# A one-core transformer block with routed experts: the second routing's counting products moved into the fourth conv batch, the attention start freed of a constant tile, the last shared-expert pieces spread over the statistics and the second routing

## The chip, the cores and the metric

The kernel runs on one core of one Trainium2 chip. The metric is device time in microseconds (us) of one execution. TensorE is written PE, its weight loads PEld, VectorE DVE, ScalarE ACT, GpSimd POOL; SP (SyncE) only issues transfers here. Each engine runs its own instruction list in order and waits on semaphores that other engines or transfers raise.

## The reference, cut to what matters

```
xn = layernorm(x)                            # x: 4 x 1024 x 128, so 4096 tokens
attn: conv1 (512 channels, 5 taps) -> gelu -> conv2 -> +xn -> layernorm
      4 layers of linear attention, per batch of 1024 tokens:
        q = gelu(h Wq + bq) + 0.21 ; k = gelu(h Wk + bk) + 0.21 ; v = h Wv + bv
        z  = 1 / (q . mean(k) + 1e-6)
        kv = rope(k)^T v / n ; out = rope(q) kv * z ; h = layernorm(out + h)
      f = gelu(h W1 + b1) W2 + b2 ; layernorm(f + h)
moe:  shared = (silu(xn sg) * (xn su)) sd
      scores = sigmoid(xn gate) + bias ; best 4 of 8 groups, then top 6 of 64 experts
      routed = sum over the 6 experts of weight * (silu(xn eg) * (xn eu)) ed
out = x + attn(xn) + shared + routed
```

## The kernel before, in words

Everything is float32 except the 0/1 table of picked experts, which is bf16. The 4096 tokens are four batches of 1024, and a batch is eight tiles of 128 tokens. The order on every engine is written out by hand; there is no planner.

**Front part.** DVE normalises x. PE turns the tokens feature-major and computes the gate logits. PE then runs four conv batches (the loop over `b`, lines 1263 to 1276), each eight `conv1` products with a gelu on ACT behind each, and then `conv2`. Between conv batch 1 and conv batch 2 PE runs the shared expert, `shared()`: eight pieces of 512 tokens. For each piece PE does an up product, ACT a silu, DVE `shared_gated(j)`, PE `shared_down(j)` and DVE `shared_sum(j)`, which adds the piece to x.

**Routing.** Tokens go in two parts of 2048. `route(p)` on DVE (lines 591 to 698) picks six experts per token, and gives out `pick_ready` when the picked table is there. PE's `count(p)` sums that table over the tokens of a tile into PSUM banks 4 and 7. DVE scans the counts, PE's `place_in_run(p)` gives each token its place among the tokens of its tile, and DVE works out a row address for each token and expert (`addr_ready`). Banks 4 and 7 are also those of the shared expert's down products and of the odd conv batches' turned output. So `count(1)` waits for the last `shared_sum`, and `conv_turn(3)` waits until DVE has read what `place_in_run(1)` left.

**Scatter.** POOL waits for `addr_ready` of part 0 and copies token rows to DRAM in expert order by indirect transfers: 96 for part 0 and then 96 for part 1, in rounds of eight (line 491), with a wait at each round for the transfers of an earlier round of the same group (`scattered`). Later it fetches the experts' results back in the same way (line 505), part 0 and then part 1.

**Conv statistics.** DVE's `conv_copy(b)` and `conv_stats(b)` take a conv batch's output and its moments; `conv_scale()` turns the moments of two batches into scales by three Newton steps. ACT's `normalized(n)` applies them (`xh_ready`), PE's `back(n)` turns the result feature-major. `conv_stats(2)` waits for `xh_ready` of two, that is for `normalized(1)`.

**Attention, first part.** `attention(0, 4)` is the first layer, four steps n = 0 to 3. The denominators add a product with the tile `shift_m`, which holds 0.21 everywhere (line 1340). That tile lies in the region `w`, which the conv's intermediate `h1` uses before. DVE fills it at line 858, after the last `conv_scale()`, and gives `shift_ready`. PE waits for `shift_ready` at line 1432, ahead of the whole attention.

**SP's queue.** SP issues in this order: the loads of the front, the fills and conv loads; `load_tile_experts(0)`; the rope table; then, after `c2_ps` says that all eight halves of conv2 are done, the attention weights `wqkv` and `bv` and the two feed-forward weights; then `load_tile_experts(1)` (a small write of the second part's expert numbers to DRAM, a wait until it has landed, and a read back); then the 8 MB of expert weights (lines 421 and 422). After that it waits for part 0's scatters and for three and a bit attention steps (`kvden_ps` of 4), and starts the expert rows.

**Experts.** 80 chunks of 512 rows, 40 per part. `pipeline` (PE's call is line 1482) overlaps four stages: at step s PE does `rows_T(s+1)`, `gate_up(s)`, `gated_T(s-1)`, `down(s-2)`. SP loads a chunk's rows (line 429) and stores its results (line 433), loads being four buffers ahead. Before it loads chunk 40, the first of part 1, SP calls `scatters_done(1)`, which waits until all of POOL's 192 scatters have landed; the store of chunk 33 and everything after stand behind that wait. Then come attention steps 4 to 15, the feed-forward part and the output, where DVE's `add_routed` (line 909) waits for POOL's fetched rows.

Of the kernel before, what the change touches and what calls it, by code (L numbers as in the profile page):

```python
# [25 lines left out]
ALU = mybir.AluOpType  # L26
# [7 lines left out]
BT = N // P  # L34
# [49 lines left out]
def block_kernel(nc, a, out):  # L84
    consts_at, consts_n = const_table()
    with ExitStack() as ctx:
# [424 lines left out]
        def _(dve):  # L511
# [78 lines left out]

            def route(p):

                dve.wait_ge(sig_ready, XCHUNKS // 4 * (p + 1))
                sc = scores[p][:, :, 0:E]
                dve.tensor_tensor(sc, sc, gbias.unsqueeze(1).broadcast_to([P, TP, E]), ALU.add)
                dve.drain()
                dve.tensor_reduce(gs[:, :, 0:G], sc.rearrange("p t (g e) -> p t g e", e=EG), AX.X, ALU.max)
                dve.drain()

# [9 lines left out]
                dve.drain()  # L609
                sce = sc.rearrange("p t (g e) -> p t g e", e=EG)  # L610
# [4 lines left out]
                dve.drain()  # L615
                dve.memset(top8[:, :, K:], BIG)
# [207 lines left out]
            def shared_gated(j):  # L824
                dve.wait_ge(shs_ready, j + 1)
                if j >= 2:
                    dve.wait_ge(shd_ps, j - 1)
                dve.tensor_tensor(shh[j % 2], shs[j % 2], bank[2 + j % 2][:, :], ALU.mult).then_inc(shh_ready, 1)

            def shared_sum(j):  # L830
                dve.wait_ge(shd_ps, j + 1)
                dst = x_tm[:, j * CT:(j + 1) * CT, :].rearrange("p t f -> p (t f)")
                dve.tensor_tensor(dst, dst, bank[DOWN_BANKS[j % 2]][:, :], ALU.add).then_inc(shd_read, 1)

# [6 lines left out]
            shared_gated(1)  # L841
            shared_sum(0)
            conv_stats(1)
            shared_gated(2)
            shared_sum(1)
# [12 lines left out]
            dve.memset(shift_m, SHIFT)  # L858
            dve.drain().then_inc(shift_ready, 1)
# [274 lines left out]
        def _(pe):  # L1134
# [128 lines left out]
            for b in range(B):  # L1263
# [13 lines left out]
            count(1)  # L1277
# [286 lines left out]
```

## Time and profile before

| what | value |
|---|---|
| median of 3 runs | 740.2 us (738.6 to 740.54) |
| the profiled execution's own time | 736.39 us |
| its span (first to last instruction) | 734.6 us |
| mean granted PE clock | 0.97 |
| busy: PE, PEld, DVE, ACT, POOL | 641.1, 512.2, 513.6, 366.0, 492.9 us |
| by engine on the chain that ended last | PE 79%, DVE 10%, ACT 6% |

Busy is the time in which an engine executed something; a row of the timeline gives start, duration, engine, source line, operation and how many were merged, with the idle time before it and what ended that in brackets. A row of the waits gives who waited for whom, us in total, how many times, and the longest. The granted clock is a share of PE's full 2.4 GHz.

### The profile page before, as it was taken

The page shows a single profiled execution, that of the slowest core. Times are in us where ns is not written, and L with a number is a line of the kernel's source. Part 1 is how long each engine was busy: PE and PEld are TensorE (multiplying, and loading weights), DVE is VectorE, ACT ScalarE, POOL GpSimd, SP SyncE. Part 2 cuts the span into 40 slices and gives each one's busy share as a digit, 9 for nine tenths or more (in the row PEclk, how much of TensorE's full clock was granted, in tenths as well). Part 3 has the DMA queues.
Part 4 walks back from the last instruction along what each step waited for, and adds up shares of the span by engine and source line. Part 5 has one row for each costly group of instructions (what it writes and reads, how often), then busy time and mean ns, then how long its engine had stood idle before and what let it go on. Part 6 is the DMA issues. An engine that isn't in the chain of part 4 may idle for free.

```text
span 734.6 us, 15721 instructions
## 1 busy us (share of the span) xinstructions
PE 641.1 (87%) x4568; PEld 512.2 (70%) x4569; DVE 513.6 (70%) x1806; ACT 366.0 (50%) x749; POOL 492.9 (67%) x417
## 2 busy tenths in 40 slices
PE   0799878717999699999999996999999999998991
PEld 0743443215778699999999995777777777765771
DVE  5999669482677666666666664577778787846676
ACT  0653235412666455555555553565666555576330
POOL 1140677775777777771588888888878888888700
PEclk9999999957999999999999999999999999999997
DMA  9999999776113388887799984322213232233312
GB/s 302 192 140 404 156 354 357 245 296 262 51 49 109 122 267 269 263 266 235 244 255 251 249 213 95 38 34 36 44 45 37 34 37 37 34 37 37 38 38 78
DMA packets 71769, 114.68 MB, mean 156 GB/s; under 512 B 10658, under 2 KB 42660, under 8 KB 68772
## 3 DMA queue, kind: packets, MB, share of 16 engines
q1 hardware_dynamic: 41508, 88.76, 39.9%
q0 software_dynamic: 30208, 25.29, 18.5%
q8 instruction: 25, 0.41, 0.2%
q14 instruction: 28, 0.23, 0.1%
HBM read 55.02 MB, written 58.98 MB: 155 GB/s over the span
## 4 chain that ended last, share of the span: by engine, by line
PE 79%; DVE 10%; ACT 6%; issue 2%; DVEq 2%; DMA 1%; SPq 0%; ACTq 0%
PE bank L1473 10%; PE bank L1454 10%; PE bank L1314 8%; PE bank L1297 6%; PE bank L1446 5%; PE bank L1366 4%; PE bank L1149 4%; PE bank L1376 4%; PE bank L1367 4%; PE bank L1388 3%; PE bank L1207 3%; PE bank L1462 2%; PE bank L1179 2%; PE bank L1352 2%; PE bank L1169 2%
## 5 line engine op out<-in xcount | busy, mean ns | idle before, releaser
L505 POOL DMA_INDIRECT xn_r<-rows_out,addr x192 | 284.8, 1483 | 77.6 <-issue 58.2
L491 POOL DMA_INDIRECT rows_in<-xn_r,addr x192 | 190.4, 991 | 57.9 <-issue 51.2
L1454 PE MATMUL bank<-arena,u 128*128 x640 | 85.2, 276 | 0.3 <-ACT u L1106 0.3
L1473 PE MATMUL bank<-arena,u 128*128 x640 | 85.5, 277 | 0.0
L1473 PEld LDWEIGHTS bank<-arena,u 128*128 128x128 f32 x640 | 78.6, 194 | 0.3 <-issue 0.2
L1454 PEld LDWEIGHTS bank<-arena,u 128*128 128x128 f32 x640 | 78.3, 193 | 0.6 <-issue 0.6
L1106 ACT ACTIVATE u<-bank 128x512 f32<-128x512 f32 x80 | 47.7, 597 | 59.7 <-PE bank L1446 59.6
L870 DVE TENSOR_TENSOR u<-u,bank 128x256 f32<-128x256 f32 x80 | 33.6, 420 | 58.7 <-ACT u L1114 56.0
L1314 PE MATMUL bank<-u 128*128 128x130 f32 x512 | 64.3, 287 | 8.6 <-DVE u L775 8.6
L1314 PEld LDWEIGHTS bank<-u 128*128 128x128 f32 x512 | 62.7, 202 | 9.1 <-DVE u L775 9.1
L1297 PE MATMUL bank<-h_fm,w 128*128 128x512 f32 x128 | 62.6, 612 | 1.4 <-ACT u L1011 1.4
L942 ACT ACTIVATE u<-u,nmr,rstd_r 128x128 f32<-128x128 f32 x160 | 63.5, 482 | 0.3 <-issue 0.3
L895 DVE TENSOR_TENSOR u<-bank,row_w 128x512 f32<-128x512 f32 x80 | 55.3, 692 | 2.6 <-PE bank L1473 1.8
L1366 PE MATMUL bank<-w,u 128*128 128x128 f32 x256 | 51.1, 281 | 5.9 <-ACT w L1043 5.9
L1367 PE MATMUL bank<-w,u 128*128 128x128 f32 x256 | 49.5, 275 | 0.0
L1446 PE MATMUL bank<-cst,u 128*128 128x128 f32 x320 | 47.9, 273 | 1.2 <-ACT h_fm L959 1.2
L959 ACT ACTIVATE h_fm<-bank,cols 128x512 f32<-128x512 f32 x40 | 31.4, 785 | 29.5 <-PE bank L1179 29.5
L1366 PEld LDWEIGHTS bank<-w,u 128*128 128x128 f32 x256 | 38.8, 191 | 8.9 <-ACT w L1043 8.9
L1114 ACT ACTIVATE u<-bank 128x256 f32<-128x256 f32 x80 | 30.7, 384 | 24.6 <-PE bank L1454 24.3
L1367 PEld LDWEIGHTS bank<-w,u 128*128 128x128 f32 x256 | 38.9, 192 | 0.0
L1446 PEld LDWEIGHTS bank<-cst,u 128*128 128x128 f32 x320 | 37.8, 142 | 1.4 <-issue 1.4
L1297 PEld LDWEIGHTS bank<-h_fm,w 128*128 128x128 f32 x128 | 23.1, 201 | 19.3 <-issue 15.1
(178 smaller groups left out, 1222.8 us busy)
## 6 DMA issues: line engine op xcount, KB each, us to landing
rows_in<-arena SPq DMA_DIRECT2D x20, 1032.0 KB, 16.4
u<-rows_in SPq DMA_DIRECT2D x80, 258.0 KB
rows_out<-u SPq DMA_DIRECT2D x80, 256.0 KB
arena<-in_wgu SPq DMA_DIRECT2D x1, 4096.0 KB, 13.7
arena<-in_wed SPq DMA_DIRECT2D x1, 4096.0 KB, 24.0
arena<-x_pairs SPq DMA_DIRECT2D x16, 255.5 KB, 11.6
rows_in<-xn_r,addr POOLq DMA_INDIRECT x192
xn_r<-rows_out,addr POOLq DMA_INDIRECT x192, 3.2
```

What stands on the lines that cost most here:

```text
L491: pool.indirect_dma_start(xs[p][:, :], bass.IndirectOffsetOnAxis(addr[:, q:q + 1].bitcast(U32), 0), xn_w[:, t, :], None).then_inc(scattere ...
L505: pool.indirect_dma_start(routed[:, t, :], None, ys[p][:, :], bass.IndirectOffsetOnAxis(addr[:, q:q + 1].bitcast(U32), 0), compute_op=ALU. ...
L895: dve.tensor_tensor(yo[r].rearrange("p (t f) -> p t f", f=H), bank[6 + b][:, :].rearrange("p (t f) -> p t f", f=H), row_w[:, r, :].unsquee ...
L942: ins = act.activation(xh[:, t, :], src[:, t, :], ACT.Identity, bias=nmr[:, r, t:t + 1], scale=rstd_r[:, r, t:t + 1])
L1106: act.activation(xT[b], bank[b][:, :], ACT.Copy).then_inc(rowsT_ready, 1)
L1297: pe.matmul(bank[hf][:, :], wqkv[:, l, m, :], h_fm[:, b * N + hf * HALF:b * N + (hf + 1) * HALF], start=True, stop=True).then_inc(qk_ps, 1)
L1314: ins = pe.matmul(bank[3][:, 0:H + 2], part[:, t * P:(t + 1) * P], ht[r][:, t, :], start=(t == 0 and k == 0), stop=(t == BT - 1 and k == 1))
L1366: pe.matmul(o, qc[r][:, s:s + P], kva[:, :], start=True, stop=False)
L1367: ins = pe.matmul(o, qs[r][:, s:s + P], kvb[:, :], start=False, stop=True)
L1446: ins = pe.transpose(bank[b][:, t * P:(t + 1) * P], xg[r][:, t, 0:H], ident)
L1454: ins = pe.matmul(bank[2 + b][:, t * P:(t + 1) * P], xT[b][:, t * P:(t + 1) * P], wgu_sb[:, bass.ds(expert(r, t), 1), :].rearrange("p a v ...
L1473: ins = pe.matmul(bank[6 + b][:, t * P:(t + 1) * P], hT[b][:, t * P:(t + 1) * P], wed_sb[:, bass.ds(expert(r, t), 1), :].rearrange("p a v ...
```

## The change

Five edits. (1) `shared_gated` and `shared_sum` are defined earlier, and `shared_step(j)` is the pair of `shared_gated(j)` and `shared_sum(j - 1)`. Steps 3 and 4 stand inside the first `conv_scale`, steps 5, 6 and 7 and the last sum inside `route(1)`. (2) `count(1)` and `place_in_run(1)` move from behind conv batch 3 into it, at its head and ahead of its seventh `conv1`. (3) `shift_m` is filled directly after `route(1)`, behind a wait for the end of conv2. (4) PE waits for `shift_ready` in the first `denominator_turn` only. (5) DVE's waits for `te_out` and `attn_in` change places.

```diff
 def route(p):
     dve.wait_ge(sig_ready, ...)
+    if p: shared_step(5)
     ... (bias added, group maxima)
+    if p: shared_step(6)
     ... (best groups: max, match_replace, gmask)
+    if p: shared_step(7)
     ... (mask, top 8 of the scores)
+    if p: shared_sum(XCHUNKS - 1)
     ... (picked table -> pick_ready, weights, scan, addresses)

-def conv_scale():
-    scale_of(2 * BT, EPS_LN, rstd2)
+def conv_scale(first):
+    dve.drain(); bn_aggr x16
+    if first: shared_step(3)
+    dve.drain(); root_start; root_step; root_step
+    if first: shared_step(4)
+    root_step; dve.drain()
     ... (nmr2, stats_ready)

 # DVE
-conv_scale()
-for j in range(3, XCHUNKS):
-    shared_gated(j)
-    shared_sum(j - 1)
-shared_sum(XCHUNKS - 1)
+conv_scale(True)
 route(1)
+dve.wait_ge(c2_ps, 2 * B)
+dve.memset(shift_m, SHIFT)
+dve.drain().then_inc(shift_ready, 1)
 for b in (2, 3):
     conv_copy(b)
     conv_stats(b)
-conv_scale()
+conv_scale(False)
+dve.wait_ge(attn_in, 32)
 dve.wait_ge(te_out, 16 * PARTS)
-dve.wait_ge(attn_in, 32)
-dve.memset(shift_m, SHIFT)
-dve.drain().then_inc(shift_ready, 1)
 attention(0, EXPERTS_AT)

 # PE, loop over b
-    if b == 1:
-        count(0)
+    if b % 2:
+        count(b // 2)
     for g in range(CG):
-        if b == 1 and g == CG - 2:
-            place_in_run(0)
+        if b % 2 and g == CG - 2:
+            place_in_run(b // 2)
         ...
-count(1)
 pe.wait_ge(c1_done, CG * B)
 back(0)
-place_in_run(1)
 back(1)
 conv_turn(3)

 def denominator_turn(n):
     pe.wait_ge(den_ready, n + 1)
+    if n == 0:
+        pe.wait_ge(shift_ready, 1)
 ...
 pe.wait_ge(attn_in, 32)
-pe.wait_ge(shift_ready, 1)
 attention(0, EXPERTS_AT)
```

## Rows read from the trace of the kernel before

**Rows 1.** Timeline of DVE, from the first conv_scale to the first attention step.
```profile
89.48 1.17 DVE L545 BATCH_NORM_AGGREGATE mv<-stats 128x2 f32<-128x6 f32 x16
...
106.62 1.22 DVE L595 TENSOR_TENSOR u<-u 128x1024 f32<-128x1024 f32 x1
...
113.41 1.23 DVE L611 TENSOR_TENSOR u<-u 128x1024 f32<-128x1024 f32 x1
...
120.41 2.50 DVE L621 TENSOR_SCALAR u<-u 128x1024 bf16<-128x1024 f32 x1
...
139.95 2.33 DVE L648 TENSOR_TENSOR_SCAN u<-u,bank 128x512 f32<-128x512 f32 x2 [8.90 <-PE bank L1220]
...
157.80 1.64 DVE L734 BATCH_NORM_STATS2 stats<-u 128x6 f32<-128x128 f32 x8
...
164.39 0.17 DVE L858 MEMSET w<- 128x128 f32 x1 [0.24 <-issue]
...
171.85 1.23 DVE L762 SCALAR_TENSOR_TENSOR u<-u,xn_fm 128x1024 f32<-128x1024 f32 x1 [1.39 <-ACT u L1017]
```

**Rows 2.** Timeline of PE, conv batches 2 and 3 to the first attention step.
```profile
105.81 7.60 PE L1149 MATMUL bank<-arena 96*128 96x512 f32 x16
...
139.31 0.60 PE L1220 MATMUL bank<-u 128*128 128x512 bf16 x2
...
146.16 1.11 PE L1179 MATMUL bank<-cst,u 128*128 128x128 f32 x4 [3.21 <-ACT u L942]
...
149.09 1.91 PE L1193 MATMUL bank<-cst,h_fm 128*128 128x128 f32 x8
164.83 1.08 PE L1169 MATMUL bank<-cst,h_fm 128*128 128x128 f32 x4 [13.82 <-DVEq L859]
...
176.79 3.62 PE L1314 MATMUL bank<-u 128*128 128x130 f32 x15 [4.34 <-DVE u L775]
```

**Rows 3.** Waits of SP's own queue, whole span.
```profile
SPq L403 <- DMA tile_expert<-u: 35.5, 2, 30.9
...
SPq L428 <- DMA rows_in<-xn_r,addr: 2.1, 1, 2.1
```

**Rows 4.** Timeline of POOL: a scatter round's end, the last scatter, the last fetch.
```profile
176.30 0.20 POOL L487 COPY xn_r<-wk 128x8 f32<-128x8 f32 x1 [4.34 <-DMA rows_in<-xn_r,addr]
...
332.57 0.95 POOL L491 DMA_INDIRECT rows_in<-xn_r,addr  x1 [0.30 <-issue]
...
694.43 1.54 POOL L505 DMA_INDIRECT xn_r<-rows_out,addr  x1 [0.30 <-issue]
```

**Rows 5.** Timeline of SP: row load of chunk 40.
```profile
335.60 0.33 SPq L429 DMA_DIRECT2D u<-rows_in  x1
```

**Rows 6.** Timeline of PE: rows_T of chunk 4 and of chunk 40.
```profile
253.83 0.64 PE L1446 MATMUL bank<-cst,u 128*128 128x128 f32 x4
...
341.77 0.60 PE L1446 MATMUL bank<-cst,u 128*128 128x128 f32 x4
```

**Rows 7.** Windows: us, busy (x) of PE, PEld, DVE, ACT, POOL; PE clock, DMA share, GB/s.
```profile
92.00:106.00 14.00, 10.23 (x54) 7.12 (x54) 7.91 (x19) 3.67 (x5) 10.66 (x13) 1.00 1.03 344
177.00:182.00 5.00, 5.00 (x24) 5.00 (x25) 0.00 (x0) 0.00 (x0) 3.78 (x5) 0.50 0.13 40
250.00:335.00 85.00, 85.00 (x754) 85.00 (x752) 55.02 (x137) 46.70 (x103) 64.08 (x73) 0.98 0.87 265
```

**Rows 8.** Issues by line: how many, KB each, median us from issue to landing.
```profile
out<-x_tm SPq DMA_DIRECT2D x8, 256.0 KB, 2.6
```

**Rows 9.** Timeline of SP: row load of chunk 4.
```profile
249.14 0.33 SPq L429 DMA_DIRECT2D u<-rows_in  x1
```

**Rows 10.** Timeline of SP between the attention weights and the expert weights.
```profile
139.44 0.35 SPq L411 DMA_DIRECT2D w<-in_wqkv  x1
...
145.97 0.33 SPq L401 DMA_DIRECT2D tile_expert<-u  x1
...
151.60 0.34 SPq L421 DMA_DIRECT2D arena<-in_wgu  x1
```

More of the change, by code:

```diff
@@ L589, in _, with shared_gated, shared_sum, shared_step @@
                     conv_weights()
+            def shared_gated(j):
+                dve.wait_ge(shs_ready, j + 1)
+                if j >= 2:
+                    dve.wait_ge(shd_ps, j - 1)
+                dve.tensor_tensor(shh[j % 2], shs[j % 2], bank[2 + j % 2][:, :], ALU.mult).then_inc(shh_ready, 1)
+            def shared_sum(j):
+                dve.wait_ge(shd_ps, j + 1)
+                dst = x_tm[:, j * CT:(j + 1) * CT, :].rearrange("p t f -> p (t f)")
+                dve.tensor_tensor(dst, dst, bank[DOWN_BANKS[j % 2]][:, :], ALU.add).then_inc(shd_read, 1)
+            def shared_step(j):
+                shared_gated(j)
+                shared_sum(j - 1)
             def route(p):
@@ L594, in route @@
                 sc = scores[p][:, :, 0:E]
+                if p:
+                    shared_step(5)
                 dve.tensor_tensor(sc, sc, gbias.unsqueeze(1).broadcast_to([P, TP, E]), ALU.add)
@@ L598, in route @@
                 dve.drain()
+                if p:
+                    shared_step(6)
                 for t in range(TP):
@@ L609, in route @@
                 dve.drain()
+                if p:
+                    shared_step(7)
                 sce = sc.rearrange("p t (g e) -> p t g e", e=EG)
@@ L615, in route @@
                 dve.drain()
+                if p:
+                    shared_sum(XCHUNKS - 1)
                 dve.memset(top8[:, :, K:], BIG)
@@ L734, in conv_stats @@
                     dve.bn_stats(stats[:, b % 2 * BT + t, :], xo2[b % 2][:, t, :])
-            def conv_scale():
-                scale_of(2 * BT, EPS_LN, rstd2)
+            def conv_scale(first):
+                dve.drain()
+                for t in range(2 * BT):
+                    dve.bn_aggr(mv[:, t, :], stats[:, t, :])
+                if first:
+                    shared_step(3)
+                dve.drain()
+                root_start(2 * BT, EPS_LN, rstd2)
+                root_step(2 * BT, rstd2)
+                root_step(2 * BT, rstd2)
+                if first:
+                    shared_step(4)
+                root_step(2 * BT, rstd2)
+                dve.drain()
                 dve.scalar_tensor_tensor(nmr2, mv[:, :, 0], -1.0, rstd2, ALU.mult, ALU.mult)
@@ L821, in attention @@
                     pair_scale()
[L824 to L833, printed above, removed]
             route(0)
@@ L840, in _ @@
             conv_stats(0)
-            shared_gated(1)
-            shared_sum(0)
+            shared_step(1)
             conv_stats(1)
-            shared_gated(2)
-            shared_sum(1)
-            conv_scale()
-            for j in range(3, XCHUNKS):
-                shared_gated(j)
-                shared_sum(j - 1)
-            shared_sum(XCHUNKS - 1)
+            shared_step(2)
+            conv_scale(True)
             route(1)
+            dve.wait_ge(c2_ps, 2 * B)
+            dve.memset(shift_m, SHIFT)
+            dve.drain().then_inc(shift_ready, 1)
             for b in (2, 3):
```

## The prediction

> **What bounds the kernel now.** I read the waits first, then the timelines of DVE and PE between 85 and 180 us, then SP's queue and POOL, since they say how much of a gain in the front part reaches the end.
>
> Two holes lie in the front part. DVE stands still for 8.90 us ahead of its scan at 139.95, because PE's count(1) sits behind conv batch 3 and is only issued at 139.31 [rows 1, 2]. The picked table had been ready since 120.41 + 2.50 = 122.91 [rows 1]. And PE stands still for 13.82 us ahead of its first attention instruction at 164.83, until DVE has filled the constant tile at 164.39 [rows 1, 2]. After that PE is the engine of the chain, at 79% of the span.
>
> The third thing to see is far behind both. SP waited 2.1 us for POOL's scatters before it could load the rows of chunk 40 [rows 3]. POOL's last scatter ran from 332.57 to 333.52 [rows 4], and SP's load of chunk 40 went out at 335.60 [rows 5]. PE used those rows at 341.77 [rows 6]. Part 1 of the experts can't start before the scatters are in, and the scatter train starts when the first routing ends, which the change leaves alone. So whatever PE gains before that point meets a date that another engine sets. That date, not the holes, decides the size of the gain.
>
> **The change part by part.** Times are those of the profiled execution, 736.39 us, which is 3.8 under the median of 740.2; I carry the difference over unchanged.
>
> *Shared pieces moved.* Nothing is added: the same instructions stand elsewhere. In 92 to 106 DVE was busy 7.91 of 14.00 us [rows 7], so up to 6.1 us of waiting for silus and down products get filled with statistics and routing. The second routing's work keeps its length, so the table compare at 120.41 comes some 5 us sooner, at about 115.3, and the table is ready at 117.8. But the last gated product now stands ahead of the mask step of line 611. That step starts 7.0 us ahead of the compare (113.41 to 120.41 [rows 1]); with the last sum (about 0.7) between, the mask starts at 107.7, and the last gated product ends one sum earlier, at 107.0. PE's last down product, about 1 us, follows, so conv batch 2 starts at 108.0 where it started at 105.81 [rows 2]: 2.2 us later.
>
> *count(1) and place_in_run(1) moved.* Two bf16 pairs of 0.44 us each (the 0.60 of the row at 139.31 overlaps what comes next). At conv batch 3's head the table (117.8) is ready by then (123.4), so PE doesn't wait. There ACT's normalisation holds PE up anyway and hides the first pair; the second lies on PE's path: 0.4. Conv2 of batch 3 ends at 139.3 + 2.2 + 0.4 = 141.9. DVE's hole of 8.90 goes. The scan starts at about 126, the addresses of part 1 are ready near 139.3, 14 us sooner. Nobody needs them then: POOL is still busy with part 0.
>
> *The constant tile moved.* Its fill (0.17 [rows 1]) now stands behind the wait for conv2, at 141.9, and queued behind that wait are the copies and statistics of batches 2 and 3. They aren't held by it for long, for the statistics of batch 2 need normalized(1), which ended at 146.1 (PE's row at 146.16 waited for it [rows 2]) and now ends 2.4 later, at 148.5. The next late thing is PE's conv_turn(3), at 149.09 + 1.91 [rows 2], now to about 153.3. DVE copies its last half by 154.1, and statistics and scales take 6.6 us as before (157.80 to 164.39 [rows 1]): 160.6.
>
> *PE freed of the tile.* PE starts the attention at about 153.3 instead of 164.83. Its first projections need the same 7 us as before (164.83 to 171.85), so both are ready near 160.6; one small step of key means (0.6) later DVE starts the queries at 161.2. From there to the first key-value product it is 4.94 us as before (171.85 to 176.79 [rows 1, 2]): 166.1. Attention, and the experts' start behind it, comes 10.6 us sooner. From both sides: not under 6 (if DVE has to redo its waits in full), not over the 13.82 of the hole.
>
> *What the date leaves of it.* Chunk 40 would be wanted at 341.77 - 10.6 = 331.2. Its rows can't be asked for before the scatters are in. The load then takes between 2.6 us (a transfer of 256 KB by the same queue [rows 8]) and 4.7 (chunk 4, asked for at 249.14 with three others behind it and used at 253.83 [rows 6, 9]). I take 2.9, near the first, since SP's queue is empty after a long wait. With the date as it was: 335.60 + 2.9 = 338.5, a gain of 3.3 instead of 10.6.
>
> *Does the date move?* POOL waited 4.34 us ahead of 176.30 for scatters that shared the engines with the 8 MB of expert weights [rows 4]. Those weights are issued behind the write of the expert numbers: written at 145.97, weights at 151.60 [rows 10]. That write now finds its numbers ready and goes right behind the attention weights, which start at 141.9 instead of 139.44 [rows 10]. If it lands as fast as it did (5.6 to the weights from an issue at 143.8) the weights start at 149.4, 2.2 sooner. If it lands behind all that is queued ahead of it, as the first such write did (30.9 us [rows 3]), the weights start up to 2.4 later. I take 1.1 later, since the queue ahead is 1.5 MB only and the rope table no longer overlaps it, and the end of POOL's wait moves as the weights do. The Trainium skill (DMA: Bandwidth & Descriptors, Queues, rings and completion order) says that descriptors of one issuing queue are taken in ring order on each engine; by that rule the later end holds, and the trace's 30.9 us agrees. So the load goes out at 336.7 and chunk 40 starts at 339.6: 2.2 gained, between 5.8 (333.4 + 2.6) and -0.9 (338.0 + 4.7).
>
> *The clock.* PE will stand still from 331.2 to 339.6, some 8 us. After each idle stretch of 3 to 14 us in this trace the granted clock fell to 0.50: in 177 to 182, behind the 4.34 us wait, it was 0.50 with PE busy all 5.00 us, which costs 2.5; in 250 to 335, behind a wait of 3 us, the mean was 0.98, which costs 0.02 x 85 = 1.7 [rows 2, 7]. I take 1.7, an expert stretch like the new one.
>
> *The sum.* 2.2 - 1.7 = 0.5 us faster. That is 735.9 for the profiled execution, 739.7 for the median. With the ends: from 5.8 - 1.7 = 4.1 faster to 0.9 + 2.5 = 3.4 slower, 736.1 to 743.6. Behind chunk 40 nothing gives or takes: the experts are PE's own pace (busy 85.00 of 85.00 [rows 7]) and POOL's fetches, which begin when part 0 is stored and shift as PE does, ended at 696, well before the end [rows 4].
>
> **The rivals.**
> (a) *The date doesn't bind.* For it: SP waited only 2.1 us, once. Against it: the wait is on all 192 scatters, POOL had no idle time to give between 176 and 333, and PE reached chunk 40 only 3.3 us behind the earliest possible. If I have the order in SP's queue wrong, the full 10.6 arrives: 729.6.
> (b) *Weights and load both late: slower.* The write of the expert numbers lands behind everything, the weights start 2.4 later, POOL's wait grows by that, and the held-up loads and stores crowd each other so that chunk 40 takes 4.7: 0.9 later than before, and a clock at half for 2.5: 743.6. It decides for slower as soon as chunk 40's start comes less than 1.7 us sooner than before. For it: the rows of the first write. Against it: an empty queue at the moment of the load.
> (c) *POOL's wait goes.* If the weights start sooner and the round's wait of 4.34 us falls by 2.2 or more, chunk 40 is ready by 336.3 or earlier: gain 5.5 to 7.6, less 1.7: 735.5, at best 734.3. For it: the numbers are ready 14 us sooner. Against it: ring order.
> (d) *The front gains nothing*, because DVE's waits for normalized(1) take the place of the tile's. Against it: they end at 148.5. It would give the late conv batch alone, 2.2 slower: 742.4.
>
> **How the numbers follow.** The forecast, that the scatter date takes nearly all: 0.70, at 739.7, its own range 737 to 742. (a) 0.05, (b) 0.12, (c) 0.10, (d) 0.03. A change of under 0.3% (2.2 us) can't be told from none here. Within the forecast's case about a sixth is over 2.2 faster and a tenth over 2.2 slower. Faster: 0.12 + 0.05 + 0.09 = 0.26. Slower: 0.07 + 0.10 + 0.02 = 0.19. Same: 0.55. The range of 8 in 10: 735.8 to 743.0.
>
> **What would show it.** In the trace of after: DVE's scan with no wait ahead of it, some 13 us sooner; PE's first attention product at 153 or so, the first key-value product near 166; SP waiting some 14 us for the scatters where it waited 2.1; PE idle for about 8 us in the middle of the experts, half a clock behind that, and chunk 40 no more than a few us ahead of 341.77. Wrong: no such hole, and a span shorter by ten; or a last scatter that moved by more than 3 us.

## The result, and the profile after

The kernel after takes 733.87 us, median of 5 executions (732.68 to 736.64), against 740.16 (738.6 to 740.54) of the kernel before beside it: a ratio of 0.9925 (95%: 0.9906 to 0.9944). I had forecast 739.7, between 735.8 and 743.0, most likely no measurable change. It is faster by 0.75%, more than forecast, and outside the range. Run twice more unchanged, the kernel after gave 734.74 (ratio 0.993 [0.9906, 0.9954]) and 735.11 (0.997 [0.9945, 0.9995]).

The profiled executions show none of that: 736.39 us before, 736.64 after, with spans of 734.6 and 734.8. The median of before lies 3.8 above its profiled execution, that of after 2.8 below. So two things need explaining: what the trace shows inside this pair, and where the 6 us between the medians lie.

DVE in the kernel after (start, duration, line, operation, the idle time before and what ended it), beside [rows 1]:

```profile
97.57 0.69 DVE L595 TENSOR_TENSOR arena<-arena,bank 128x512 f32<-128x512 f32 x1 [0.21 <-issue]
...
115.75 2.37 DVE L645 TENSOR_SCALAR u<-u 128x1024 bf16<-128x1024 f32 x1
...
126.70 2.33 DVE L672 TENSOR_TENSOR_SCAN u<-u,bank 128x512 f32<-128x512 f32 x2 [0.44 <-PE bank L1240]
...
144.60 0.17 DVE L872 MEMSET w<- 128x128 f32 x1 [2.34 <-PE bank L1229]
...
150.86 1.65 DVE L758 BATCH_NORM_STATS2 stats<-u 128x6 f32<-128x128 f32 x8 [4.49 <-ACT u L962]
...
154.96 1.54 DVE L747 COPY u<-bank 128x256 f32<-128x256 f32 x4 [2.45 <-PE bank L1213]
```

The picked table is ready at 115.75 + 2.37 = 118.12 where it was 122.91. The scan starts at 126.70 with 0.44 us of waiting, where it started at 139.95 after 8.90. The tile is filled at 144.60, where it was 164.39. DVE's waits haven't gone, they have shrunk and moved: for conv2 (2.34), for ACT's normalisation (4.49), for PE's turn of batch 3 (2.45).

PE in the kernel after, beside [rows 2]:

```profile
107.69 2.08 PE L1268 MATMUL bank<-u,arena 128*128 128x128 f32 x8 [4.36 <-DVE arena L595]
109.56 8.71 PE L1169 MATMUL bank<-arena 96*128 96x512 f32 x16
...
126.28 0.38 PE L1240 MATMUL bank<-u 128*128 128x512 bf16 x1 [0.16 <-issue]
...
134.31 0.60 PE L1247 MATMUL bank<-u 128*128 128x512 bf16 x2
...
155.50 0.93 PE L1189 MATMUL bank<-cst,h_fm 128*128 128x128 f32 x4
...
168.75 2.54 PE L1332 MATMUL bank<-u 128*128 128x130 f32 x10 [6.38 <-DVE u L811]
```

Attention starts at 155.50 (before 164.83), without a stall, and the first key-value product at 168.75 (before 176.79): 8.0 us sooner. There is a new hole of 4.36 us ahead of the last down product, and that product takes 2.08 us (1.16 for the one before it): the granted clock is at 0.50, the lower of its two levels (1.2 GHz), behind the hole. Conv batch 2 starts at 109.56, 3.75 later than before.

SP's waits after, beside [rows 3], then SP's timeline, beside [rows 5, 10]:

```profile
SPq L403 <- DMA tile_expert<-u: 39.2, 2, 29.9
...
SPq L428 <- DMA rows_in<-xn_r,addr: 11.5, 1, 11.5
```

```profile
144.54 0.35 SPq L411 DMA_DIRECT2D w<-in_wqkv  x1
...
146.45 1.36 SPq L401 DMA_DIRECT2D tile_expert<-u  x1
157.14 0.24 SPq L403 DMA_DIRECT2D te_row<-tile_expert  x1
157.88 0.34 SPq L421 DMA_DIRECT2D arena<-in_wgu  x1
...
323.06 0.35 SPq L433 DMA_DIRECT2D rows_out<-u  x1
335.04 0.33 SPq L429 DMA_DIRECT2D u<-rows_in  x1
```

POOL after, beside [rows 4]:

```profile
186.43 0.20 POOL L487 COPY xn_r<-wk 128x8 f32<-128x8 f32 x1 [1.67 <-DMA rows_in<-xn_r,addr]
...
332.69 0.96 POOL L491 DMA_INDIRECT rows_in<-xn_r,addr  x1 [0.30 <-issue]
...
693.62 1.54 POOL L505 DMA_INDIRECT xn_r<-rows_out,addr  x1 [0.30 <-issue]
```

POOL's wait of 4.34 us at 176.30 has become one of 1.67 at 186.43, yet the last scatter is where it was. The profile's group of the 192 scatters (busy, mean ns of one, idle before) shows what took the difference. After, then before:

```profile
L491 POOL DMA_INDIRECT rows_in<-xn_r,addr x192 | 193.3, 1007 | 57.9 <-issue 51.2
```

```profile
L491 POOL DMA_INDIRECT rows_in<-xn_r,addr x192 | 190.4, 991 | 57.9 <-issue 51.2
```

The scatters themselves take 2.9 us more, against 2.7 less of waiting, and the train starts 0.4 later (76.15 for 75.73). The last one goes out as before (332.57 before, 332.69 after), and so does the load of chunk 40 (335.60, 335.04). SP now waits 11.5 us for the scatters, where it waited 2.1. PE arrives early and stands still (beside [rows 6]; then windows of both kernels: us, busy and count of PE, PEld, DVE, ACT, POOL, granted clock, DMA share, GB/s, after, then before):

```profile
330.96 1.06 PE L1492 MATMUL bank<-arena,u 128*128 x8
337.94 1.12 PE L1465 MATMUL bank<-cst,u 128*128 128x128 f32 x4 [5.92 <-DMA u<-rows_in]
```

```profile
332.00:340.00 8.00, 1.90 (x8) 1.50 (x8) 0.96 (x3) 0.60 (x1) 1.35 (x2) 0.82 0.54 177
340.00:345.00 5.00, 5.00 (x30) 5.00 (x29) 1.61 (x4) 1.36 (x3) 0.00 (x0) 0.61 0.57 218
```

```profile
332.00:340.00 8.00, 8.00 (x75) 8.00 (x74) 5.44 (x14) 4.12 (x10) 1.22 (x2) 1.00 0.77 246
340.00:345.00 5.00, 5.00 (x48) 5.00 (x47) 3.33 (x9) 2.84 (x7) 0.00 (x0) 1.00 0.75 245
```

In 340 to 345 PE is busy all 5.00 us in both, and shows 30 products where it showed 48. The chain that ended last (shares of the span) says the same in one line. After, then before:

```profile
PE 52%; POOL 26%; issue 9%; DVE 5%; DMA 3%; ACT 3%; DVEq 1%; SPq 0%; ACTq 0%; POOLq 0%
```

```profile
PE 79%; DVE 10%; ACT 6%; issue 2%; DVEq 2%; DMA 1%; SPq 0%; ACTq 0%
```

The end of the kernel now goes back through POOL's scatters (26% of the span). The ledger of the pair closes with attention step 4 and DVE's last addition. After, then before:

```profile
454.58 6.43 PE L1332 MATMUL bank<-u 128*128 128x130 f32 x32 [4.26 <-DVE u L811]
...
730.48 1.29 DVE L929 TENSOR_TENSOR x_tm<-x_tm,xn_r 128x512 f32<-128x512 f32 x2
```

```profile
455.24 5.49 PE L1314 MATMUL bank<-u 128*128 128x130 f32 x32 [4.26 <-DVE u L775]
...
730.23 1.29 DVE L909 TENSOR_TENSOR x_tm<-x_tm,xn_r 128x512 f32<-128x512 f32 x2
```

Chunk 40 starts 3.83 sooner (341.77 to 337.94). From there to step 4 after takes 116.64 us and before 113.47, 3.17 more; the clock is at 0.50 from about 338 to 344 us there, and at full before. The 0.66 that are left, and 0.25 more, go behind step 4, where the clock is at 0.50 for 6.8 us and was for 3.4.

### The profile page after: what moved, and what is told of

Read it like the earlier page. It is cut to its first block, busy times and chain, and to the rows that moved or that the text cites. A ratio compares the mean times of both kernels' runs of the same rounds, so it can differ in the third digit from the quotient of the medians.

```text
span 734.8 us, 15718 instructions
## 1 busy us (share of the span) xinstructions
PE 645.2 (88%) x4566; PEld 516.4 (70%) x4569; DVE 514.6 (70%) x1806; ACT 365.9 (50%) x749; POOL 495.1 (67%) x417
## 4 chain that ended last, share of the span: by engine, by line
PE 52%; POOL 26%; issue 9%; DVE 5%; DMA 3%; ACT 3%; DVEq 1%; SPq 0%; ACTq 0%; POOLq 0%
POOL rows_in L491 25%; PE bank L1332 6%; PE bank L1492 5%; PE bank L1473 5%; PE bank L1315 4%; PE bank L1396 4%; PE bank L1408 3%; PE bank L1386 3%; PE bank L1387 3%; PE bank L1465 3%; DMA rows_in<-xn_r,addr 2%; PE bank L1169 2%; PE bank L1199 2%; PE bank L1372 1%; PE bank L1189 1%
## 5 line engine op out<-in xcount | busy, mean ns | idle before, releaser
L491 POOL DMA_INDIRECT rows_in<-xn_r,addr x192 | 193.3, 1007 | 57.9 <-issue 51.2
L1332 PE MATMUL bank<-u 128*128 128x130 f32 x512 | 64.8, 288 | 10.6 <-DVE u L811 10.6
L1465 PE MATMUL bank<-cst,u 128*128 128x128 f32 x320 | 49.4, 279 | 7.1 <-DMA u<-rows_in 5.9
L1169 PE MATMUL bank<-arena 96*128 96x512 f32 x64 | 35.8, 698 | 1.8 <-ACT w L987 1.8
```

The lines of the kernel that those rows point to most:

```text
L491: pool.indirect_dma_start(xs[p][:, :], bass.IndirectOffsetOnAxis(addr[:, q:q + 1].bitcast(U32), 0), xn_w[:, t, :], None).then_inc(scattere ...
L1169: pe.matmul(bank[g % 2][:, :], w1c[0:K6, g, :], x6[0:K6, b % 2, g, :], start=True, stop=True).then_inc(c1_ps, 1)
L1332: ins = pe.matmul(bank[3][:, 0:H + 2], part[:, t * P:(t + 1) * P], ht[r][:, t, :], start=(t == 0 and k == 0), stop=(t == BT - 1 and k == 1))
L1465: ins = pe.transpose(bank[b][:, t * P:(t + 1) * P], xg[r][:, t, 0:H], ident)
```

## The experiments

My theory D: the front gains 8 to 10 us, and the date of part 1's scatters takes most of it at chunk 40. The rivals: the gain is lost or never made in the front; or the late expert weights set the date. Ratios are to runs of the kernel before on the same chip, with 95% intervals. "First kv" is PE's first key-value product of attention step 0, "step 4" that of step 4.

**Both kernels again.**

> The kernel before, unchanged, as a second profiled execution. Theory D (the scatter date): the gain of the front part, 8.0 us at the first key-value product of the profiled pair (176.79 to 168.75), is cut at chunk 40, and how much is cut hangs on how late PE arrives there. The first profiled execution of before, 736.39, was 3.8 under the median of its other runs; if this one is near 740, something ahead of chunk 40 is later in it, chunk 40 comes near 345 instead of 341.77, SP waits 0 to 1 us for the scatters, and the last scatter is within 1 us of 332.57. Theory P (the pair misled by luck behind chunk 40): chunk 40 is at 341 to 342 again and the difference stands behind 350. Ratio against before 1.000 within 0.002.

Measured: 736.97 (734.29 to 740.23), ratio 0.9981 [0.9959, 1.0002].

> The changed kernel, unchanged, as a second profiled execution. Theory D: SP waits 8 to 14 us for the scatters, chunk 40 starts 2.5 to 3.2 us behind SP's load, between 336 and 339, and what varies is the date and the time at half clock behind the hole. Theory P: the hole is there, but its total with the clock behind it differs by under 1 us from the first execution, and the time is 3 us lower for something behind 350. Ratio 0.990 to 0.995.

Measured: 734.74 (732.93 to 736.32). Last scatter 331.56, load of chunk 40 at 333.95, SP's wait 9.1 us, PE's stall 3.59 us ahead of 336.94. The pattern of after repeats. The kernel before against itself came out 2.7 us lower than the median of those beside it (739.65), which was the first hint that its executions don't agree. Its profiled execution (736.67) is no example of the slow ones either: first kv came at 175.26, 1.5 sooner than in the first.

**Without the date.** Of the scatters of part 1, those of two of the six experts of each token (32 of 96) are left out, so those rows never reach the experts.

```diff
-    for k in range(K):
+    for k in range(K - 2 * p):
         ... (indirect scatter)
```

> The kernel before with two of the six scatter rounds of part 1 left out (32 of 192 scatters, so the rows of two experts per token stay zero in part 1): the date lies some 40 us earlier and can't bind. Theory D: in before the date costs nearly nothing, so the time stays within 2 us of before (738 to 741). Rival: if before's usual execution is already held at chunk 40, it gets 2 to 4 us faster.

> The changed kernel with the same 32 scatters of part 1 left out. Theory D: with the date out of the way no hole stands in the experts, no half clock behind it, and the whole of the front's gain arrives: 8 to 10 us under before_short, so 730 to 732. Rival (the date costs nothing in usual executions, the gain is 6.3 for another reason): the same 734 as the changed kernel, 6 under before_short.

Measured: before_short 736.55 (0.9966 [0.9941, 0.9991]), after_short 726.34 (0.9815 [0.9787, 0.9843]). The last scatter of after_short comes at 288.85, SP doesn't wait for it, PE has no stall. Step 4, after_short and then before_short:

```profile
445.56 1.67 PE L1332 MATMUL bank<-u 128*128 128x130 f32 x6 [4.26 <-DVE u L811]
```

```profile
455.39 0.90 PE L1314 MATMUL bank<-u 128*128 128x130 f32 x3 [4.26 <-DVE u L775]
```

A front that is 9.2 us sooner (first kv 167.69 against 176.86) arrives as 9.8 at step 4 and 10.2 in the medians. Both missed the range that I had expected. after_short came out at 726.34 and not at 730 to 732. before_short came out not at 738 to 741 but 3.1 us under the median beside it, where the rival had put it (2 to 4). That is no clear sign of a date that binds in the kernel before, for the unchanged before_again had 736.97 in the same set. The large gain of after_short is what speaks for theory D.

**The date met elsewhere.** The experts come after six attention steps instead of four, so they start some 30 us later (the first chunk is turned at 263.86 in after_e6, at 233.98 in the kernel after), and chunk 40 with them.

```diff
-EXPERTS_AT = 4
+EXPERTS_AT = 6
```

> The changed kernel with EXPERTS_AT = 6: two more attention steps ahead of the experts, so PE reaches chunk 40 some 32 us later and the scatter date can't bind; nothing is left out. Theory D: the hole and the half clock behind it go, and the front's gain arrives: 726 to 728, as with the shortened scatters (726.3), unless POOL's fetches, which begin 25 us later and last 341 us, now end behind 725 and hold the last sums: then 730 or more. Rival: no change, 733 to 735.

> The kernel before with EXPERTS_AT = 6, the control: its date binds by 0 to 1 us only, so theory D expects 737 to 740, the same as before within 0.3%, or slower by the fetches ending later (their end near 729). Rival (the placing of the experts is worth something by itself): 3 or more us faster.

Measured: after_e6 726.57 (725.65 to 728.0), ratio 0.9845 [0.981, 0.988]; before_e6 739.04, ratio 1.0017 [0.9994, 1.0041]. All 192 scatters stay (the last at 335.49), and SP and PE no longer wait for them. So the change is worth 12.5 us in these medians once the date is out of the way (10.2 in the pair of the section above), and the later experts alone are worth nothing. after_e6 computes everything and beats both kernels: the change and this one constant belong together. POOL's last fetch is now near the end: it goes out at 716.59, 4 us ahead of DVE's last addition (720.55).

**The parts of the change, each alone.**

> Only edit 1 (shared pieces inside the statistics and the second routing) on the kernel before. Theory: the picked table is ready 4 to 5 us sooner but count(1) waits for the end of conv batch 3, which now ends 3 to 4.5 us later, and everything behind it too: the first key-value product near 180 and the time 742 to 744, slower than before. Rival (the pieces save DVE time on the path): 736 to 738.

Measured: 742.65, ratio 1.0078 [1.0051, 1.0106]. The hole ahead of the last down product (4.33 us), conv batch 2 at 110.07, first kv at 182.91. Alone it is a loss, since nobody uses the earlier table.

> Only edit 2 (count(1) and place_in_run(1) inside conv batch 3) on the kernel before. Theory D: DVE's scan starts near 131 to 132 and the addresses are ready near 144; DVE then waits for normalized(1) (146) and conv_turn(3) (151), its scales end near 158, PE's attention starts there instead of 164.8: first key-value product 6 us sooner. Cut by the date to 734 to 737. Rival: DVE's wait for normalized(1) eats it all: 739 to 740.

Measured: 739.68, ratio 1.0031 [1.0012, 1.005]. Not the expected gain: the tile still holds PE back (a wait of 7.95 us in the profile). The profiled execution is the fastest of its 13 (732.78), with a conv batch 1 that starts 3.8 us sooner than in before; see the table below.

> Only the constant tile's edits (3, 4, 5) on the kernel before: filled right after the second routing, waited for by PE at the first denominators. Theory D (front gain, cut by the scatter date): DVE still scans near 140 and its scales end near 164.3, so the first key-value product comes at 164.4 + 0.5 + 4.9 = 169.8 instead of 176, 6 to 7 us sooner; the date at chunk 40 cuts it, SP waits 8 to 10 us, and the time is like the changed kernel's, 734 to 737. Rival: the tile edit is worth nothing without the counting products moved, because DVE is late anyway: 739 to 740.

Measured: 734.79 (733.45 to 739.75), ratio 0.9986 [0.9965, 1.0006]. First kv 173.84 instead of the expected 169.8, behind a wait of 12.03 us for DVE: DVE's late routing takes the tile's place. The median is as low as that of the whole change (733.87 to 735.11), but the kernel before beside it had 736.99, so no gain can be told.

**The parts in pairs.**

> Edits 2 to 5 without edit 1: the shared pieces stay ahead of the second routing. Theory: the moved pieces only delay conv batch 2 (109.56 against 105.81 in the two profiled executions), so without them conv2 ends near 139.9, the scales near 158, the first key-value product near 163.8: 12 to 13 us sooner than before, 5 sooner than the changed kernel. By theory D the date at chunk 40 takes all of that surplus, SP waits 13 to 15 us and the time stays at 733 to 735, like the changed kernel. Rival (moved pieces are what makes it fast): slower than the changed kernel by 2 or more.

Measured: 736.64, ratio 0.9982 [0.9962, 1.0003], with first kv at 175.18 instead of the expected 163.8. PE of this kernel:

```profile
126.17 0.59 PE L1221 MATMUL bank<-u 128*128 128x512 bf16 x2 [1.60 <-issue]
...
136.53 1.03 PE L1228 MATMUL bank<-u 128*128 128x512 bf16 x2 [3.56 <-DVE u L648]
137.36 3.62 PE L1150 MATMUL bank<-arena 96*128 96x512 f32 x4
```

Without the shared moves the table comes too late for the new place of the products. PE waits 3.56 us inside conv batch 3, and four conv1 products behind it take 3.62 us where they take 1.88 at full clock. That is what the shared moves are for.

> The kernel after, with the constant tile filled where it was (behind the last conv_scale) and PE waiting for it ahead of the whole attention. Theory D (the scatter date at chunk 40 takes what comes early, what comes early is the sum of the parts): the front loses the tile's share again, PE starts its attention only when the tile is there, so the first key-value product comes at about 171 to 174 us instead of 169; SP still waits for the scatters, 3 to 7 us; the date still trims, so the time is at most 3 us over the kernel after: 735 to 738, ratio to before 0.993 to 0.999. Rival (the tile carries the whole gain): the time goes back to that of before, ratio 0.999 to 1.003, and the first key-value product comes at 176 or later. Rival (the tile carries nothing once the shared pieces and the counts are moved): ratio 0.991 to 0.994, as the kernel after.

Measured: 734.91 (733.2 to 735.98), ratio 0.9939 [0.9918, 0.996]. PE waits 7.99 us for the tile (13.82 before), first kv 174.83, 2 us sooner than before; SP waits 4.0 us for the scatters and PE not at all.

> The kernel after, with count(1) and place_in_run(1) behind conv batch 3 as before: the shared pieces moved and the tile freed, the counts not. Theory (the shared pieces pay only through an earlier picked table, which nobody uses here): the front is late by the 3 us of the shared pieces and gains the tile; the first key-value product at 175 to 179, SP hardly waits for the scatters (0 to 4 us), ratio to before 1.000 to 1.005. Rival (the shared pieces pay by themselves): first key-value product near 170, ratio 0.991 to 0.996.

Measured: 735.12 (733.04 to 738.03), ratio 0.9936 [0.9911, 0.996], so the expectation of no gain fell. The profiled execution is the slowest of its six (first kv 178.68, behind a wait of 12.11) and doesn't show where the others gain.

Either pair with the shared moves is level with the whole change (0.9925, 0.993, 0.997), though the whole has a front 6 us ahead of counts_shared. For counts_shared the date is at least near (SP's wait of 4.0 us); how the parts share the gain in the end time isn't settled, as the ratios of the three pairs (0.9936 to 0.9982) and of the whole change (0.9925 to 0.997) overlap. Edit 5 was never tried alone.

**The expert numbers sent early.** The write of part 1's expert numbers goes ahead of the attention weights in SP's queue.

```diff
+load_tile_experts(1)
 sp.wait_ge(c2_ps, 2 * B)
 sp.dma_start(wqkv, ...)
 ...
-load_tile_experts(1)
```

> The kernel after, with the write and read back of part 1's expert numbers moved ahead of the attention weights in SP's queue. Theory (ring order: the write took 10.7 us because it stood behind 1.5 MB of weights): the write now lands in 2 to 5 us, the attention weights go out at about the same time as before the move or up to 2 us later, the expert weights near 150 to 153 instead of 157.9. The end of part 1's scatters moves by no more than POOL's own wait of 1.7 us allows, so chunk 40's load goes out at 332.5 to 335.5 and the time is 0 to 2 us under that of the kernel after: ratio to before 0.990 to 0.993. Rival (the date hangs on when the expert weights load): the last scatter comes 3 us or more sooner, 733 or less, ratio under 0.990. Rival (the attention waits for its weights): the first key-value product comes later than 172 and SP's wait for the scatters shrinks, time unchanged.

Measured: 737.76 (734.61 to 738.87), ratio 0.9968 [0.9954, 0.9982]. SP and POOL's last scatter in this kernel:

```profile
140.25 0.22 SPq L403 DMA_DIRECT2D te_row<-tile_expert  x1
...
146.62 0.81 SPq L420 DMA_DIRECT2D arena<-in_wgu  x1
```

```profile
334.09 0.96 POOL L490 DMA_INDIRECT rows_in<-xn_r,addr  x1 [0.31 <-issue]
```

The expert weights start 11.3 us sooner (146.62 against 157.88), and the last scatter comes 1.4 later, not sooner; SP waits 11.8 us for it. So early weights don't bring the date forward. The theory's own number fell too: I had expected 0.990 to 0.993, and the time is 2.7 to 3.9 us over the medians of the kernel after. Whether the early weights push the date back isn't shown, since the kernel after wasn't run beside this one. The write took 7.9 us (132.34 to 140.25) and not 2 to 5; it stood 3 us behind the rope table.

**Holes filled.** Products that nobody reads, into an unused bank, in the hole of the shared part: 3 in the kernel before (ahead of down(3)), 4 in the kernel after (ahead of down(7)).

```diff
     shared_down(j)
     if j + 2 < XCHUNKS:
         shared_up(j + 2)
+    if j == 6:
+        for _ in range(4):
+            pe.matmul(bank[5][:, :], ident, h_fm[:, 0:HALF], start=True, stop=True)
```

> The kernel before with three idle-filling PE products (identity times old conv output into the unused bank 5, about 0.86 us each, nobody reads them) in the 3.2 us hole ahead of the shared expert's down product 3; no wait and no other order is changed. Theory C (the clock at that hole): three traces with this order show the granted clock at 0.50 for 3.4 to 6.8 us behind that hole and three show it full, and that is what parts executions of before near 736.5 from those near 740. With the hole filled the clock stays full: conv batch 2 starts near 105.7 in the profile, and nearly all executions lie at 736 to 737.5, so 0.5% to nothing under before according to how many of its executions fall that day. Rival (the spread of before comes from transfers or elsewhere): executions still spread over 735 to 741, ratio 1.000.

Measured: 738.43 (736.33 to 739.31), ratio 1.0001 [0.998, 1.0023]. The clock stays at full through the shared part, and its 12 executions lie within 3.0 us where the 29 of before beside it lay within 7.2. But they gather in the wrong place: not at 736 to 737.5, as expected, but 9 of 12 at 738.2 to 739.3. In the profile conv batch 2 starts at 107.06 instead of 105.7, since conv batch 1 starts at 62.45 where it was 61.20; between the two the kernel takes 44.61 us, as in the execution of 736.39. So the fall of the clock at this hole can't be all that makes executions of before slow.

> The changed kernel with four such products in its own hole of 4.4 us ahead of down product 7, behind which all traces of it show 6.8 us at half clock. Theory C: the front gains 2.5 to 3 us (conv batch 2 starts near 107.5 to 108, first key-value product near 166). Theory D (the scatter date): chunk 40 starts no sooner, SP's wait grows from 9 to 11.5 by those 3 us and the time stays within 1 us of the changed kernel, 733 to 735. Rival to D: 731.

Measured: 736.69, ratio 0.9987 [0.9964, 1.001], 1.7 over the expected range. First kv 167.58, 1.2 us sooner than in the first profile of after; the last scatter at 333.01, SP's wait 11.7 us and PE's stall 6.16. A better front doesn't pay here.

> The kernel after with six attention steps ahead of the experts instead of four, so that part 1's scatters are in before chunk 40 is wanted, and with four products that nobody reads put into PE's hole ahead of the down product of piece 7. Theory (the clock at half behind a hole in the shared part costs 2 to 3 us where it occurs, and without the date it reaches the end): no stretch at 0.50 near 105 us, and 0 to 3 us faster than the same kernel without the four products, 724 to 727, ratio to before 0.980 to 0.984. Rival (the four products cost as much as the clock gives back, or the fall only moves to the next hole): same as without them, 726 to 728, ratio 0.984 to 0.987.

Measured: 725.39 (720.23 to 727.11), ratio 0.9797 [0.9766, 0.9828], the lowest of all. Conv batch 2 starts at 108.21, with the clock at full. Against after_e6 (0.9845 [0.981, 0.988], on another chip) the intervals overlap, so what filling the hole is worth is not settled.

**The kernel before, for its upper group.** The executions of the kernel before lie in two groups: of the 121 beside the experiments, 50 are at or under 737.2 us and 71 at or over 738.2. How many fall in each changes from one set of runs to the next (from 1 of 17 in the lower group to 16 of 29), and the median with it (736.8 to 740.2).

> The kernel before, unchanged, for another profiled execution. Its executions lie in two groups, about 735 to 737 and 738.3 to 741.8. Theory (the hole of 3.2 us ahead of down(3) lowers the granted clock in some executions and not in others, and before has no date to absorb it): an execution of the upper group shows a stretch at 0.50 near 95 us, conv batch 2 at 107.5 to 109.5 instead of 105.8, the first key-value product at 178 to 181, and no wait or under 1 us of SP for the scatters; one of the lower group shows full clock there and a wait of 2 to 3 us. Rival (the two groups part behind chunk 40): conv batch 2 and the first key-value product lie as in the execution of 736.39 us (105.8 and 176.8), and the 3 us appear after 341 us, as a longer stretch at 0.50 or a stall of the experts or of the later attention steps.

Measured: 739.67, profiled at 740.06, in the upper group. PE in this execution, then in that of 736.39, then the window 93 to 103 us of each in the same order:

```profile
95.66 2.08 PE L1248 MATMUL bank<-u,arena 128*128 128x128 f32 x8 [3.25 <-DVE arena L828]
97.53 1.91 PE L1238 MATMUL bank<-xn_fm,u 128*128 128x512 f32 x2
...
108.95 1.45 PE L1149 MATMUL bank<-arena 96*128 96x512 f32 x3
```

```profile
95.31 1.16 PE L1248 MATMUL bank<-u,arena 128*128 128x128 f32 x8 [3.25 <-DVE arena L828]
96.30 1.02 PE L1238 MATMUL bank<-xn_fm,u 128*128 128x512 f32 x2
```

```profile
93.00:103.00 10.00, 7.34 (x23) 4.80 (x24) 4.80 (x12) 0.64 (x2) 7.85 (x9) 0.66 1.04 295
```

```profile
93.00:103.00 10.00, 7.69 (x36) 5.07 (x37) 6.02 (x13) 1.20 (x2) 7.58 (x10) 1.00 1.03 340
```

The same hole of 3.25 us stands ahead of down(3) in both. Behind it the clock falls to 0.50 in one and not in the other. Conv batch 2 starts at 108.95 instead of 105.81 (3.1 later), first kv at 180.20 instead of 176.79 (3.4), chunk 40 at 344.68 instead of 341.77 (2.9), step 4 at 458.14 instead of 455.24 (2.9), the last addition at 733.89 instead of 730.23 (3.7). PE doesn't stall at chunk 40 and SP waits 1.5 us there, so nothing absorbs the lateness. The rival, a loss behind chunk 40, takes 0.8 of the 3.7 at most.

> The kernel after, unchanged, next to it on the same chip. Theory (chunk 40 of after starts 3 us or so behind the last scatter whatever the front does): 733 to 737, ratio to before 0.991 to 0.997, lower where before's upper group is seldom; the load of chunk 40 at 333.5 to 335.5 and SP's wait 8 to 12 us. Rival (after has the same two groups and only their shares differ): a median of 737 or more when before's is 740.

Measured: 735.11 (733.1 to 737.44), beside a kernel before of 736.87: ratio 0.997 [0.9945, 0.9995]. SP waits 8.7 us, chunk 40 starts at 334.95, behind a last scatter at 329.70. What after gains depends on which group the kernel before falls into.

**The date seen in the end times.** In all five profiles in which PE stalls for 3 us or more at chunk 40, the execution's time is the start of the last scatter plus the same 404 us, though their fronts and their weights differ:

| profile | last scatter | time | difference |
|---|---|---|---|
| after_third | 329.70 | 733.10 | 403.4 |
| after_again | 331.56 | 735.23 | 403.7 |
| after | 332.69 | 736.64 | 404.0 |
| after_fill | 333.01 | 737.17 | 404.2 |
| after_te | 334.09 | 738.34 | 404.3 |

**The fronts compared like with like.** Conv batch 1, which no edit touches, doesn't start at the same time everywhere: at 56.87 to 57.40 in before_again, counts_only and after_e6, and at 60.88 to 62.55 in the other 17 profiles. The difference arises ahead of it. In the execution of 736.39, then in before_again:

```profile
37.91 3.52 PE L1141 MATMUL bank<-u,xn_fm 128*128 128x64 f32 x16
41.22 3.73 PE L1149 MATMUL bank<-arena 96*128 96x512 f32 x4
```

```profile
37.63 2.03 PE L1141 MATMUL bank<-u,xn_fm 128*128 128x64 f32 x16
39.52 1.98 PE L1149 MATMUL bank<-arena 96*128 96x512 f32 x4
```

The same products take nearly half the time in the second, though the profile has the granted clock at 1.00 in both. So first kv is better counted from the start of conv batch 1, and apart by whether the clock fell in the shared part (us, from the profiles named):

| kernel | clock at full | clock fallen |
|---|---|---|
| before | 115.6, 115.8, 116.2 (before, before_short, before_fill) | 118.4, 118.7, 119.0 (before_again, before_third, before_e6) |
| counts_only | 116.0 | |
| tile_only | | 112.1 |
| shared_only | | 120.7 |
| counts_tile | | 113.5 |
| counts_shared | | 113.5 |
| tile_shared | | 117.0 |
| after | 105.1, 105.0 (after_fill, after_e6_fill) | 107.1, 107.5, 107.2, 106.8, 107.0, 108.5 (after, after_again, after_third, after_short, after_te, after_e6) |

With the clock alike on both sides the whole change makes the front 10 to 12 us shorter. The fall costs some 2 to 3 us in either order. Of the parts, the tile alone gives 6 to 7 us, the counts nothing and the shared moves a loss of 2; together they give 11. The parts have one profile each.

## Why the prediction was wrong, point by point

**What bounds the kernel.** Right. The holes were DVE's 8.90 and PE's 13.82, and the date behind them decides: with it 2 to 6 us arrive in the medians, without it 10 to 12.5.

**The date itself.** Right in place, near in size. I had the load of chunk 40 at 336.7 and its start at 339.6; it is 335.04 and 337.94, with the 2.9 us between them that I took. Chunk 40 gained 3.8 instead of 2.2. SP waited 11.5 us and PE 5.9, where I had 14 and 8, because the front gained less than I had put in.

**Step that failed: "I carry the difference over unchanged".** The 3.8 us between the profiled execution and the median of before are no constant. The profiled execution was one of the lower group and the three timed runs were of the upper. In the upper one chunk 40 is wanted 2.9 us later (344.68 for 341.77 in before_third), so a given date takes that much less of the gain. The kernel after is held by the date, so its front's lateness doesn't reach the end. The forecast of 739.7 for the median lay 5.8 over the measured 733.87. Of these, 3.8 are the difference that was added to a kernel that doesn't carry it. Another 2.8 are that the median of after lies below its own profiled execution, the slowest of its five. That is a second term that was missing: the date itself moves from one execution to the next (last scatter at 332.69, 331.56 and 329.70 in the three profiles of after, with times of 736.64, 735.23 and 733.10), where I let it move by the weights alone. The other way go 0.7, for my sum of 735.9 for the pair in the traces stands beside 736.64; that near hit is in part luck, since chunk 40 gained 1.6 more than I had, the clock behind it took 1.5 more, and 0.9 were lost behind step 4. The sign that I passed over was in the numbers shown: an execution of 736.39 beside three of 738.6 to 740.54.

**The front.** The mechanism was right, the term too large for this pair: 8.0 us instead of 10.6. The table came as worked out (118.12 for 117.8). Conv batch 2 started at 109.56 instead of 108.0: I saw that the last down product would wait for DVE and not that the wait of 4.36 us would drop the clock; the product took 2.08 us and the 16 conv1 products behind it 8.71 instead of 7.60. Batch 3's conv2 therefore ended at 144.4 instead of 141.9, attention began at 155.50 instead of 153.3, first kv at 168.75 instead of 166.1. DVE's tile, statistics and copy followed each other as I had them. The fall of the clock is what was missing: with the hole filled and counted from conv batch 1, the front is 10.5 us shorter than that of before (105.1 for 115.6).

**The expert numbers and POOL's wait.** Missed. I had the weights 1.1 later and POOL's wait moving with them. The write took 10.7 us (146.45 to 157.14; before 145.97 to 150.86), the weights started 6.3 later, POOL's wait shrank from 4.34 to 1.67, and the last scatter stayed. The write stood right behind the attention weights. The Trainium skill (DMA: Bandwidth & Descriptors, Queues, rings and completion order) says that each DMA engine takes the descriptors of a queue in ring order; the 10.7 us agree. What I drew from the late write, a later date, didn't come: the weights started 6.3 later and the last scatter 0.1, and in after_te weights 11.3 sooner went with a scatter 1.4 later.

**The clock.** The fall behind PE's stall was right, its price too low. I took 1.7 us, a mean over 85 us of another stretch. It cost 3.17, 2.93 and 2.64 in the three profiles of after (start of chunk 40 to step 4, less the 113.47 of before), close to the 2.5 that I had at the other end. My sentence that the clock fell after each idle stretch of 3 to 14 us in the trace was a misreading: behind the hole of 3.25 us at 95.31 it stayed at 1.00 in that very trace, and just this difference comes back between executions.

**The rivals.** None came true. (a) needs the date gone, and after_short and after_e6 show its size. (b) had the late write right and the consequence wrong. (c) came nearest: POOL's wait fell by 2.7, as (c) has it, though the weights were later and not sooner; and the date didn't move, since the scatters themselves grew by 2.9. Its sum was also wrong: a gain of 5.5 less 1.7 gives 736.4 and not 735.5. (d) fell with first kv.

**Still open.** Why the clock falls behind the same hole of 3.25 us in one execution and not in the next. Why conv batch 1 starts up to 5.7 us sooner in some executions. What parts the two groups in full: the fall of the clock accounts for one pair of profiles, but filling the hole in the kernel before narrows its executions and doesn't lower their median. Where tile_shared gains. What sets POOL's last scatter, which lay between 329.70 and 335.75 over the profiles with all the scatters.

## What to carry to other kernels

Ahead of the sum, ask which group of executions the profile is from: where it lies 0.5% off the timed runs, look for what may differ between executions (here a hole behind which the clock may or may not fall, and the start of the second conv batch), and work the sum out for both, since a change that lets the kernel run against another engine's date also removes what the front's lateness costs. A gain of PE ahead of a date that POOL sets is not lost but stored: move the point at which the two meet (here one constant) and it is paid out. Parts of a change can be losses alone and gains together, so take them apart in pairs too.

## What was unexpected of the hardware

- The granted clock is not reproducible behind one and the same hole. With the old order of the shared pieces and nothing in the hole, it fell to 0.50 in 5 of 8 profiled executions (for 6.8 us in four, 3.4 in one); with the new order and its hole of 4.3 us or so, in 9 of 9. A fall of 6.8 us set PE back by 2.8 at conv batch 2, counted from conv batch 1 (47.40 against 44.61 us).
- POOL's last scatter shows no order by when the 8 MB of expert weights are issued: 332.57 for weights at 151.60, 332.69 for 157.88, 334.09 for 146.62, and 329.70 for 155.92, where the same kernel alone spreads over 3.0 us.
- The last 16 gate-logit products and the first four conv1 products took 3.52 and 3.73 us in one execution and 2.03 and 1.98 in another of the same kernel, with the granted clock shown at 1.00 in both.
- A small write behind 1.5 MB in SP's queue took 10.7 us, when issued 0.6 us behind it, and 4.9 when issued 5.2 us behind it.
